# Rows six apart: where 48 placing transfers write, and which queue loads the first expert rows

## The chip, the cores and the metric

One core of a Trainium2 chip runs the kernel. The metric is the time of one execution in microseconds (us), as the device measures it; three executions of the kernel before gave 327.29, 328.48 and 330.12 us, median 328.48. The engines are TensorE (PE; its weight loads are PEld), VectorE (DVE), ScalarE (ACT), GpSimd (POOL) and SyncE (SP), which here does nothing but issue transfers. ACT and POOL issue transfers too; "SPq" and "POOLq" in a profile are the issuing of these. TensorE's clock has two levels, 2.4 and 1.2 GHz; the profile shows them as 1.0 and 0.5.

## The reference

A transformer layer on x of shape (8, 256, 128), with an attention and a mixture of experts that both read the same normalised input:

```
xn  = layernorm(x)
# attention: 16 heads of 8, keys and values from a latent of 32
q   = xn @ W_q;  lat = layernorm(xn @ W_dkv) * gamma + beta
k   = lat @ W_uk;  v = lat @ W_uv
q, k = rope(q), rope(k)                       # rotate the 8 dimensions of a head
a   = softmax(causal(q k^T / sqrt(8))) v @ W_o
# experts: each row goes to the one expert of the largest logit
logits = xn @ Wr + br;  e = argmax(logits);  g = softmax(logits)[e]
f   = g * (gelu(xn @ W1[e] + b1[e]) @ W2[e] + b2[e])
out = x + a + f
```

## The kernel before, in words

The 2048 rows are 16 tiles of 128. The program is written out by hand: each engine has its own list of instructions, and semaphores alone order them. It has four stages.

**Routing (0 to about 35 us).** Rows are normalised and transposed, the latent and the expert logits are computed, and each row is given a slot among 23 slot tiles of 128, sorted by expert. GpSimd then scatters the normalised rows to their slots in HBM, one indirect transfer for each tile (L437), into `xs_dram`.

**Operands of the attention (about 32 to 125 us).** Queries and keys are made in four chunks of 512 rows. Each is rotated, and split into three bf16 parts whose sum is the fp32 value (`part[q][n]`, q = 0 for queries and 1 for keys, n = 0 to 2): the first by ScalarE in `first_parts` (L517), the second by ScalarE in `second_parts` (L522), the third by VectorE in `third_parts` (L750). A score is the sum of six products of parts. So the operand `stk` holds 48 rows for each head: 6 products (index k) times 8 dimensions (index d). Heads of one kind (c = 0) use the partitions 0 to 47, those of the other (c = 1) 64 to 111; partitions 48, 49, 112 and 113 carry a row of ones and the negated maxima. A part has the row 64c + 8d + s for head slot s, so a transfer has to move the heads of one dimension from eight partitions to one: this is `place_part` (L270 to L278), which issues a transfer of 128 KB (64 rows of 2 KB) for each k and c. One call of it places what one part gives. The chunks 0 and 1 are the first half: SP issues their 24 transfers, keys first, and then loads the rows of the first slots. The chunks 2 and 3 are the second half: POOL issues their 24 transfers. ScalarE may not overwrite the parts before they have been placed: at chunk 2 `first_parts` waits for the twelve transfers of the keys, and then for the twelve of the queries (semaphore `placed`). Behind these waits on ScalarE stand the copies and gelus of the experts.

**Experts (about 99 to 219 us).** For each slot tile t: TensorE transposes the rows (`rows_T`, L1052), ScalarE copies them (`copy_xT`, L552), TensorE multiplies with W1 (L1060), ScalarE takes the gelu (L559), TensorE multiplies with W2 (L1070), VectorE adds the bias (L785). Rows are loaded two tiles at a time (`load_slots`, L303, 128 KB) into two buffers, so a load waits for the transposes of two tiles before; W1 of tile t + 4 (322 KB) is loaded once the output of tile t has left (L315). Both come from SP's queue, and so does the store of the outputs (L308). The maxima of the first attention units are computed beside the last twelve tiles.

**Attention (about 212 to 328 us).** 32 units of four heads: scores, exponent, causal mask, values, and at the end of each batch the projection and the sum with x and with the gathered expert outputs. TensorE waits for the second half of the operands when ten units have been scored.

The lines that matter most are the destination of the placing, the wait of the first transposes, and the position of the loads in SP's list:

Of the kernel before, what the change touches and what calls it, by code (L numbers as in the profile page):

```python
# [12 lines left out]
P = 128  # L13
B, S, D = 8, 256, 128
H, HD = 16, 8
# [3 lines left out]
TILES = B * S // P  # L19
# [8 lines left out]
CT = B * S // CHUNKS  # L28
# [5 lines left out]
PARTS = len(Q_PARTS)  # L34
ROWS = PARTS * HD
# [9 lines left out]
def layer_program(nc, x, w_first, w_second, W_o, W1b, W2, ones, out):  # L45
    ctx = ExitStack()
    with ctx:
        def sb(name, shape, dt=F32):
            return ctx.enter_context(nc.sbuf_tensor(name, shape, dt))

        def sem(name):
            return ctx.enter_context(nc.semaphore(name))
# [48 lines left out]
        stk = sb("stk", [P, 2, SLOTS, B * S], BF16)  # L101

        xs = [sb(f"xs{i}", [P, 2, D]) for i in range(2)]
# [28 lines left out]
        xs_dram = nc.dram_tensor("xs_dram", [SLOT_TILES * P, D], F32, kind="Internal").ap()  # L132
# [68 lines left out]
        s_vc = sem("s_vc")  # L201
        s_scat = sem("s_scat")
        xs_loaded = [sem(f"xs_loaded{i}") for i in range(2)]
        xsT_done = sem("xsT_done")
        xsT_copied = sem("xsT_copied")
        pre_done = sem("pre_done")
# [63 lines left out]
        def place_part(engine, q, half, n, ready):  # L270

            engine.wait_ge(ready[q], 2 * half + 2)
            for k, which in enumerate((Q_PARTS, K_PARTS)[q]):
                if which == n + 1:
                    for c in range(2):
                        r = 64 * c + k * HD
                        engine.dma_start(stk[r:r + HD, q, :, half * 2 * CT:(half + 1) * 2 * CT],  # L277
                                         part[q][n][64 * c:64 * (c + 1), :]).then_inc(placed[half][q], 16)  # L278

        block = ctx.enter_context(nc.Block())  # L280

        @block.sync
        def _(sp):
# [6 lines left out]
            for n in range(0, SLOT_TILES, 4):  # L290
                k = min(4, SLOT_TILES - n)
# [8 lines left out]
            def load_slots(i):  # L300

                k = min(2, SLOT_TILES - 2 * i)
                sp.dma_start(xs[i % 2][:, 0:k, :], slot_rows(xs_dram, i, k)).then_inc(xs_loaded[i % 2], 16)  # L303

            def store_y(i):
                k = min(2, SLOT_TILES - 2 * i)
                sp.wait_ge(y_copied, 2 * i + k)
                sp.dma_start(slot_rows(ys_dram, i, k), y_sb[i % 2][:, 0:k, :]).then_inc(y_stored[i % 2], 16)  # L308

            def slot_rows(ap, i, k):  # L310
                return ap[2 * i * P:(2 * i + k) * P, :].rearrange("(k p) d -> p k d", p=P)

            def load_w1(t):
                e = nc.sync.value_load(expert[0:1, t:t + 1], min_val=0, max_val=E - 1)
# [5 lines left out]
            for q in (1, 0):  # L320
                for n, ready in enumerate((first_part, second_part, third_part)):
                    place_part(sp, q, 0, n, ready)
            sp.wait_ge(s_scat, 16 * TILES)
            load_slots(0)
            load_slots(1)

            def place_maxima(m):
                sp.wait_ge(nmT_copied, m + 1)
# [5 lines left out]
            for t in range(SLOT_TILES):  # L334
                i, odd = divmod(t, 2)
# [54 lines left out]
        def _(pool):  # L390
# [45 lines left out]
            for j in range(TILES):  # L436
                pool.indirect_dma_start(out=xs_dram, out_offset=bass.IndirectOffsetOnAxis(slot[:, j:j + 1], 0),  # L437
                                        in_=xn[:, j, :], in_offset=None).then_inc(s_scat, 16)

            pool.memset(v_all_pads[:, :], 0.0).then_inc(s_pad, 1)  # L440
            pool.wait_ge(s_pad, 1)
# [28 lines left out]
            for q in (1, 0):  # L470
                for n, ready in enumerate((first_part, second_part, third_part)):
                    place_part(pool, q, 1, n, ready)
# [388 lines left out]
        def _(pe):  # L861
# [63 lines left out]
            for k in range(4):  # L925
                for c in range(CHUNKS):
                    r = slice(L * c, L * (c + 1))
# [117 lines left out]
                mm(p_den[i], den_rows[:, :], attn_last[:, i * S:(i + 1) * S], start=True, stop=True).then_inc(den_done, 1)  # L1045

            def rows_T(t):
                if t % 2 == 0:
                    pe.wait_ge(xs_loaded[t // 2 % 2], 16 * (t // 4 + 1))
                if t > 0:  # L1050
                    pe.wait_ge(xsT_copied, t)
                tr(p_xsT[:, 0:P], xs[t // 2 % 2][:, t % 2, :], ident[:, :]).then_inc(xsT_done, 1)  # L1052
# [21 lines left out]
            pe.wait_ge(s_expert, 1)  # L1074
            pe.wait_ge(s_vc, 4)
            rows_T(0)
            rows_T(1)
            first_half(0)
            pe.wait_ge(s_w2, 16)
            pe.wait_ge(rot_read[1], 2 * CHUNKS)  # L1080
            for t in range(SLOT_TILES):
                if t + 2 < SLOT_TILES:
                    rows_T(t + 2)
                if t + 1 < SLOT_TILES:
                    first_half(t + 1)
                u, half = divmod(t - (SLOT_TILES - 12), 2)
                if u == 0 and half == 0:
                    for q in range(2):
                        pe.wait_ge(placed[0][q], 16 * 2 * PARTS)
                    pe.wait_ge(s_ones, 32)  # L1090
                if 0 <= u <= AHEAD and half == 0:
                    rest_of_queries(u)
                if 0 <= u < AHEAD and half == 1:
                    first_alone(u)
                second_half(t)
                if u == 2 and half == 1:
                    maxima_T(0)
                if u == 4 and half == 1:
                    pe.wait_ge(nmT_copied, 1)
                    maxima_T(1)  # L1100
# [85 lines left out]
```

## Time and profile before

| | |
|---|---|
| three executions | 327.29, 328.48, 330.12 us |
| the profiled execution | 330.04 us, of which the span of the trace is 328.3 |
| busy: PE, PEld | 197.3 us (60%), 127.0 us (39%) |
| busy: DVE, ACT, POOL | 133.8 us (41%), 113.4 us (35%), 105.2 us (32%) |
| transfers | 27.21 MB, mean 83 GB/s |
| chain that ended last | transfers 30%, PE 29%, issuing on SP 11%, DVE 10%, ACT 8%, POOL 7% |
| of these, by line | xs<-xs_dram 17%, stk<-part 9%, SPq L277 6% |

No engine is busy throughout. The page cuts the span into 40 slices of 8.2 us, and a digit is the busy share in tenths. The chain of waits goes back from the last instruction to what released each one; "DMA xs<-xs_dram" in it is time in which everything that follows waited for a load of slot rows.

### The profile page before, as it was taken

How to read it: one execution, taken by the hardware profiler on the slowest of the kernel's cores; microseconds unless marked ns; L12 is line 12 of the kernel's file. 1: busy time of each engine (PE TensorE's matmuls, PEld its weight loads, DVE VectorE, ACT ScalarE, POOL GpSimd, SP SyncE). 2: the span in 40 equal slices, each digit the busy share in tenths (PEclk: the TensorE clock that was granted, in tenths of full speed). 3: DMA queues.
4: the chain of work that ended last, by engine and by line, in shares of the span. 5: the costliest groups of instructions: out<-in, count | busy, mean ns of one | idle time of the engine just before them, and what ended most of it. 6: DMA issues, size and time to landing. Idle time of an engine off the chain costs nothing.

```text
span 328.3 us, 4969 instructions
## 1 busy us (share of the span) xinstructions
PE 197.3 (60%) x1744; PEld 127.0 (39%) x1744; DVE 133.8 (41%) x312; ACT 113.4 (35%) x227; POOL 105.2 (32%) x189
## 2 busy tenths in 40 slices
PE   0893986200007151602867677888997889889672
PEld 0752432000007151602766565653443444444342
DVE  4838676000005202000002232347766767778124
ACT  2322430001005222300443333245772736646740
POOL 4010776000000409300000000006765577676860
PEclk9999995555555858775789989899997999999997
DMA  7960626555550849998344433200010111111111
GB/s 213 283 179 4 187 81 92 78 70 70 63 64 0 131 79 138 132 109 136 86 141 112 114 112 113 67 25 13 21 30 13 35 41 36 30 42 42 52 44 34
DMA packets 25872, 27.21 MB, mean 83 GB/s; under 512 B 5044, under 2 KB 18484, under 8 KB 25844
## 3 DMA queue, kind: packets, MB, share of 16 engines
q1 hardware_dynamic: 21848, 21.11, 29.7%
q0 software_dynamic: 2944, 5.25, 10.2%
q10 hardware_dynamic: 1056, 0.52, 0.6%
q8 instruction: 15, 0.25, 0.4%
q14 instruction: 9, 0.07, 0.1%
HBM read 15.11 MB, written 5.23 MB: 62 GB/s over the span
## 4 chain that ended last, share of the span: by engine, by line
DMA 30%; PE 29%; SPq 11%; DVE 10%; ACT 8%; POOL 7%; issue 5%; DVEq 0%; POOLq 0%; ACTq 0%
DMA xs<-xs_dram 17%; DMA stk<-part 9%; SPq L277 6%; PE bank L1070 6%; POOL probs_all L454 5%; PE wide L1060 5%; PE bank L1028 3%; ACT probs_all L608 3%; PE bank L936 3%; PE bank L878 2%; DMA rot<-inv_dram 2%; ACT xnT L559 2%; POOL xn L446 2%; PE bank L947 1%; PE bank L1037 1%
## 5 line engine op out<-in xcount | busy, mean ns | idle before, releaser
L454 POOL TENSOR_SCALAR_AFFINE_SELECT probs_all<-probs_all 128x512 f32<-128x512 f32 x64 | 40.9, 663 | 114.9 <-ACT probs_all L608 114.3
L1052 PE MATMUL wide<-ident,xs 128*128 128x128 f32 x23 | 8.5, 371 | 87.3 <-DMA xs<-xs_dram 85.9
L608 ACT ACTIVATE probs_all<-wide 128x1536 f32<-128x1536 f32 x32 | 46.4, 1450 | 38.6 <-PE wide L968 38.2
L765 DVE TENSOR_REDUCE mx<-bank 128x2 f32<-128x512 f32 x64 | 41.1, 683 | 15.9 <-PE bank L947 15.8
L785 DVE TENSOR_TENSOR y_sb<-bank,w 128x128 f32<-128x128 f32 x23 | 6.7, 291 | 95.1 <-PE bank L1070 95.1
L1052 PEld LDWEIGHTS wide<-ident,xs 128*128 128x128 f32 x23 | 4.0, 173 | 91.1 <-DMA xs<-xs_dram 48.2
L277 POOL DMA_DIRECT2D stk<-part x24 | 13.5, 569 | 64.5 <-ACT part L517 51.5
L559 ACT ACTIVATE xnT<-wide,w 128x128 f32<-128x128 f32 x92 | 26.2, 368 | 20.8 <-PE wide L1060 20.8
L1070 PE MATMUL bank<-w,xnT 128*128 x184 | 30.9, 321 | 3.7 <-ACT xnT L559 3.0
L1028 PE MATMUL bank<-probs_all,v_all_pads 128*32 128x128 f32 (+1 forms) x512 | 28.1, 337 | 6.1 <-POOL probs_all L454 5.7
L1060 PE MATMUL wide<-xsT,w 128*128 128x128 f32 x184 | 31.1, 325 | 0.0
L1070 PEld LDWEIGHTS bank<-w,xnT 128*128 128x128 f32 x184 | 27.8, 231 | 6.0 <-issue 6.0
L1060 PEld LDWEIGHTS wide<-xsT,w 128*128 128x128 f32 x184 | 29.3, 241 | 0.1
L552 ACT ACTIVATE xsT<-wide 128x128 f32<-128x128 f32 x23 | 6.4, 277 | 60.8 <-PE wide L1052 60.8
L936 PE MATMUL bank<-causal_neg,ident_b 128*128 128x256 bf16 (+1 forms) x96 | 25.1, 316 | 3.7 <-DVE mx L765 2.1
L743 DVE TENSOR_TENSOR rot<-rot,part 128x512 f32<-128x512 f32 x8 | 5.5, 687 | 45.9 <-ACT part L517 45.9
L517 ACT ACTIVATE part<-rot 128x512 bf16<-128x512 f32 x8 | 5.0, 627 | 54.2 <-DMA stk<-part 46.1
L770 DVE TENSOR_REDUCE mx<-bank 128x4 f32<-128x512 f32 x32 | 21.8, 680 | 0.7 <-PE bank L959 0.5
L437 POOL DMA_INDIRECT xs_dram<-xn,slot x16 | 16.3, 1020 | 12.3 <-DVE slot L717 7.7
L1028 PEld LDWEIGHTS bank<-probs_all,v_all_pads 128*32 128x32 f32 x512 | 13.8, 110 | 16.5 <-POOL probs_all L454 9.2
L968 PE MATMUL wide<-stk 50*128 50x128 bf16 x128 | 17.9, 220 | 1.1 <-ACT probs_all L608 1.0
L959 PE MATMUL bank<-stk 48*128 48x128 bf16 x128 | 18.3, 224 | 0.3
(130 smaller groups left out, 289.9 us busy)
## 6 DMA issues: line engine op xcount, KB each, us to landing
w<-in_W1b SPq DMA_DIRECT2D x23, 322.0 KB, 3.0
stk<-part SPq DMA_DIRECT2D x24, 128.0 KB
stk<-part POOLq DMA_DIRECT2D x24, 128.0 KB, 11.4
xs<-xs_dram SPq DMA_DIRECT2D x11, 128.0 KB, 3.2
ys_dram<-y_sb SPq DMA_DIRECT2D x11, 128.0 KB, 1.9
xs_dram<-probs_all SPq DMA_DIRECT2D x5, 256.0 KB, 7.1
out_rows<-o_sb SPq DMA_DIRECT2D x8, 128.0 KB, 1.9
rot<-inv_dram SPq DMA_DIRECT2D x28, 32.0 KB
```

Source lines behind the costliest of these rows:

```text
L277: engine.dma_start(stk[r:r + HD, q, :, half * 2 * CT:(half + 1) * 2 * CT], part[q][n][64 * c:64 * (c + 1), :]).then_inc(placed[half][q], 16)
L454: pool.affine_select(out=rows, in_=rows, compare_op=ALU.is_ge, fill=0.0, base=0, pattern=[[0, G], [1, P]], channel_multiplier=-1).then_inc ...
L559: ins = nc.scalar.activation(hidT[t % 2][:, c * P:(c + 1) * P], p_pre[t % 2][:, c * P:(c + 1) * P], ACT.Gelu, bias=w1[t % 4][:, F + c:F + ...
L608: nc.scalar.activation(probs[s % 2], p_st[:, :], ACT.Exp, scale=float(HD) ** -0.5).then_inc(exp_done, 1)
L765: v.tensor_reduce(mx[:, pp, 1, c, uu, :], bk.rearrange("p (a n) -> p a n", n=S), AX.X, ALU.max).then_inc(sm_read, 1)
L770: v.tensor_reduce(mx[:, pp, 0, :, uu, :], p_a.rearrange("p (c a n) -> p c a n", c=2, a=2), AX.X, ALU.max).then_inc(sm_read, 1)
L936: mm(bk, ident_b[:, :], causal_neg[:, :].unsqueeze(1).to_broadcast([P, bk.shape[1], P]), start=True, stop=False, skip_group_check=True)
L959: return mm(p_a[:, to:to + P], queries(u, c, a, 0, P, ROWS), keys(u, c, a, 0, ROWS), start=False, stop=(c == 1 and a == 1), skip_group_che ...
L968: return mm(p_st[:, to:to + P], keys(s, c, a, 1, SH), queries(s, c, a, P, S, SH), start=True, stop=True)
L1028: ins = mm(p_o[32 * h:32 * h + 32, q + S - n:q + S], v_pad[g][:, (t * G + h) * VW:(t * G + h + 1) * VW], probs[s % 2][:, lo + k * n:lo + ( ...
L1060: ins = mm(p_pre[t % 2][:, c * P:(c + 1) * P], w1[t % 4][:, c * P:(c + 1) * P], xsT[t % 2][:, :], start=True, stop=True)
L1070: ins = mm(p_y[:, 0:D], hidT[t % 2][:, c * P:(c + 1) * P], w2[:, bass.ds(e * (FC * D) + c * D, D)], start=(c == 0), stop=(c == FC - 1))
```

## The change

Two edits. First, the order of the 48 operand rows: dimension d of product k was row 64c + 8k + d, and is now row 64c + 6d + k. The six rows of a dimension stand together, and the eight rows that one placing transfer writes are six apart (for k = 0 and c = 0: the partitions 0, 6, 12, 18, 24, 30, 36, 42; before: 0 to 7). Queries and keys change alike, so the sum over the 48 rows is the same. Number, size, source and order of the placing transfers stay.

Second, the two loads of the slot tiles 0 to 3 leave SP's list, where they stood behind the 24 placing transfers and the wait for the scatters. POOL issues them, right behind its sixteen scatters and a wait for these, ahead of two steps that clear and fill the value pads. They have semaphores of their own.

```
         xs_loaded = [sem(f"xs_loaded{i}") for i in range(2)]
+        xs_first = [sem(f"xs_first{i}") for i in range(2)]
...
             for k, which in enumerate((Q_PARTS, K_PARTS)[q]):
                 if which == n + 1:
                     for c in range(2):
-                        r = 64 * c + k * HD
-                        engine.dma_start(stk[r:r + HD, q, :, half * 2 * CT:(half + 1) * 2 * CT],
+                        engine.dma_start(stk[64 * c + k:64 * c + ROWS:PARTS, q, :, half * 2 * CT:(half + 1) * 2 * CT],
                                          part[q][n][64 * c:64 * (c + 1), :]).then_inc(placed[half][q], 16)
...
                 for n, ready in enumerate((first_part, second_part, third_part)):
                     place_part(sp, q, 0, n, ready)
-            sp.wait_ge(s_scat, 16 * TILES)
-            load_slots(0)
-            load_slots(1)
...
                 pool.indirect_dma_start(out=xs_dram, out_offset=bass.IndirectOffsetOnAxis(slot[:, j:j + 1], 0),
                                         in_=xn[:, j, :], in_offset=None).then_inc(s_scat, 16)
+
+            pool.wait_ge(s_scat, 16 * TILES)
+            for i in range(2):
+                pool.dma_start(xs[i][:, :, :], slot_rows(xs_dram, i, 2)).then_inc(xs_first[i], 16)
...
             def rows_T(t):
-                if t % 2 == 0:
-                    pe.wait_ge(xs_loaded[t // 2 % 2], 16 * (t // 4 + 1))
+                if t % 2 == 0 and t < 4:
+                    pe.wait_ge(xs_first[t // 2], 16)
+                elif t % 2 == 0:
+                    pe.wait_ge(xs_loaded[t // 2 % 2], 16 * (t // 4))
```

The list of SP around the end of the first half's placing (part1 is of the keys, part0 of the queries; `[waits ...]` names the semaphores), before:

```order
L277 DMA stk<-part0_1 8x8x1024 [waits second_part0]
L277 DMA stk<-part0_1 8x8x1024 x3
L277 DMA stk<-part0_2 8x8x1024 [waits third_part0]
L277 DMA stk<-part0_2 8x8x1024
L303 DMA xs0<-xs_dram 128x2x128 [waits s_scat]
L303 DMA xs1<-xs_dram 128x2x128
L314 TENSOR_LOAD expert [waits y_copied]
```

The same place on SP now:

```order
L277 DMA stk<-part0_1 8x8x1024 [waits second_part0]
L277 DMA stk<-part0_1 8x8x1024 x3
L277 DMA stk<-part0_2 8x8x1024 [waits third_part0]
L277 DMA stk<-part0_2 8x8x1024
L315 TENSOR_LOAD expert [waits y_copied]
```

SP has nothing between its last placing transfer and the wait for the output of the first expert tile. The list of POOL from the scatters to the second half's placing, now:

```order
L435 DMA xs_dram<-xn,slot 2944x128 [waits s_xna,s_zero,s_xn,s_slot]
L435 DMA xs_dram<-xn,slot 2944x128 x15
L440 DMA xs0<-xs_dram 128x2x128 [waits s_scat]
L440 DMA xs1<-xs_dram 128x2x128
L442 MEMSET v_all_pads 128x1024
L445 MEMSET v_all_pads 128x8x8 [waits s_pad]
L445 MEMSET v_all_pads 128x8x8 x3
L277 DMA stk<-part1_0 8x8x1024 [waits first_part1]
L277 DMA stk<-part1_0 8x8x1024 x5
```

The wait for the scatters and the two loads are new here; the pads and the second half's placing stand behind them.

## Rows read from the trace of the kernel before

**Rows 1.** The page, part 2: transfers in 40 slices of 8.2 us.

```profile
DMA  7960626555550849998344433200010111111111
GB/s 213 283 179 4 187 81 92 78 70 70 63 64 0 131 79 138 132 109 136 86 141 112 114 112 113 67 25 13 21 30 13 35 41 36 30 42 42 52 44 34
```

**Rows 2.** Waits: who waited for whom, us in total, times, longest.

```profile
PE wide L1052 <- DMA xs<-xs_dram: 85.9, 11, 39.6
ACT part L517 <- DMA stk<-part: 46.1, 2, 23.4
```

**Rows 3.** Timeline, 50 to 125 us: start, length, instruction, idle time before and releaser.

```profile
70.06 7.05 SPq L303 DMA_DIRECT2D xs<-xs_dram  x2
73.88 0.63 ACT L517 ACTIVATE part<-rot 128x512 bf16<-128x512 f32 x1 [23.38 <-DMA stk<-part]
98.58 0.63 ACT L517 ACTIVATE part<-rot 128x512 bf16<-128x512 f32 x1 [22.69 <-DMA stk<-part]
98.93 0.45 PE L1052 MATMUL wide<-ident,xs 128*128 128x128 f32 x1 [39.57 <-DMA xs<-xs_dram]
100.51 0.26 ACT L552 ACTIVATE xsT<-wide 128x128 f32<-128x128 f32 x1
```

**Rows 4.** Chain of waits, 44 to 110 us: start, length, what.

```profile
46.09 0.84 SPq L277
...
58.35 0.61 SPq L277
...
68.28 30.22 DMA stk<-part
```

**Rows 5.** Transfers, 70 to 98 us: 40 slices of 0.7 us, and SP's queue.

```profile
DMA  5557645555585554554554645555555555554555
GB/s 61 76 50 117 111 50 61 76 53 61 73 146 59 73 50 53 85 50 53 85 53 53 85 50 59 79 53 61 73 53 61 76 50 64 73 59 59 69 50 59
...
q1 hardware_dynamic: 1345, 1.88, 55.4%
```

**Rows 6.** Busy by windows, 38 to 42 us: engines, clock, DMA share, GB/s at the end.

```profile
38.00:42.00 4.00, 4.00 (x5) 1.17 (x4) 2.75 (x5) 3.36 (x7) 3.09 (x4) 1.00 0.84 289
```

**Rows 7.** Chain of waits, 106 to 176 us.

```profile
107.35 0.36 SPq L315
...
107.77 10.73 DMA xs<-xs_dram
...
123.92 8.92 DMA xs<-xs_dram
...
137.97 16.05 DMA xs<-xs_dram
...
159.04 0.36 SPq L315
...
165.57 0.36 SPq L315
```

**Rows 8.** Transfers, GpSimd's queue: 106 to 119, 119 to 134, 134 to 155 us.

```profile
q0 software_dynamic: 480, 0.79, 40.5%
...
q0 software_dynamic: 466, 0.77, 32.9%
...
q0 software_dynamic: 974, 1.59, 69.7%
```

**Rows 9.** Timeline of POOL, 25 to 240 us.

```profile
52.90 1.08 POOL L437 DMA_INDIRECT xs_dram<-xn,slot  x1 [0.30 <-issue]
...
106.92 3.46 POOL L277 DMA_DIRECT2D stk<-part  x6 [51.50 <-ACT part L517]
...
125.59 7.76 POOL L277 DMA_DIRECT2D stk<-part  x14 [0.56 <-DVE part L750]
```

**Rows 10.** From issue to landing: line L277, then tile xs from 155 to 220 us.

```profile
DMA to landing us min/median/max: 4.4/11.4/21.0
...
DMA to landing us min/median/max: 1.8/2.9/3.2
```

More of the change, by code:

```diff
@@ L275, in place_part, with slot_rows @@
                     for c in range(2):
-                        r = 64 * c + k * HD
-                        engine.dma_start(stk[r:r + HD, q, :, half * 2 * CT:(half + 1) * 2 * CT],
+                        engine.dma_start(stk[64 * c + k:64 * c + ROWS:PARTS, q, :, half * 2 * CT:(half + 1) * 2 * CT],
                                          part[q][n][64 * c:64 * (c + 1), :]).then_inc(placed[half][q], 16)
+        def slot_rows(ap, i, k):
+            return ap[2 * i * P:(2 * i + k) * P, :].rearrange("(k p) d -> p k d", p=P)
         block = ctx.enter_context(nc.Block())
@@ L308, in store_y @@
                 sp.dma_start(slot_rows(ys_dram, i, k), y_sb[i % 2][:, 0:k, :]).then_inc(y_stored[i % 2], 16)
-            def slot_rows(ap, i, k):
-                return ap[2 * i * P:(2 * i + k) * P, :].rearrange("(k p) d -> p k d", p=P)
             def load_w1(t):
```

## The prediction

> **What bounds the kernel now.** Start with the transfers in slices [rows 1]. From the seventh slice (49 us) to the twelfth (98 us) the DMA digits stand at 5 and 6, yet only 63 to 92 GB/s move; slices two and five moved 283 and 187. From the fourteenth to the nineteenth (107 to 156 us) the digits are 8 and 9, once 4, at 79 to 138 GB/s. The engines that move the data are occupied and deliver little. Now the waits [rows 2]: TensorE waits 85.9 us for slot rows, once for 39.6 us, and ScalarE 46.1 us for placing transfers. The timeline of the first of these stretches [rows 3] shows which wait ends last. SP starts the two slot loads only at 70.06 us, behind its 24 placing transfers. TensorE gets the first rows at 98.93. But ScalarE was released at 98.58 only, from its wait for the placed queries, and the copy that TensorE's result needs (L552, at 100.51) stands behind that. So two waits end together, and **an earlier load alone would save nothing**: the queries' placing holds ScalarE to 98.58. The chain [rows 4] says the same: issue after issue of L277 from 46.09, and then 30.22 us of placing.
>
> In the second stretch the chain goes through three loads of slot rows, of 10.73, 8.92 and 16.05 us [rows 7], while a load takes 2.9 us later [rows 10]. The second half's placing runs beside them, issued by POOL from 106.92 and 125.59 [rows 9].
>
> **Why the placing is slow.** In the slices of 0.7 us from 70 to 98 us [rows 5] the rate stands at 50 or 53 GB/s in 14 of 40 and never below. A floor that is met so often looks like one transfer alone that runs against a fixed limit; it goes higher where two transfers overlap, or where the slot loads bring in other engines (digits 6 and 7). SP's queue took 55.4% of 16 engines for 28 us, 248 engine-us, for 1.88 MB: 7.6 GB/s for each engine at work. From 38 to 42 us, when transfers wrote to all 128 partitions, the share was 0.84 at 289 GB/s [rows 6]: 289 / (0.84 x 16) = 21.5 GB/s for each. So it isn't the engine that limits; what the placing has of its own is that eight engines write into eight neighbouring rows. The Trainium skill (SBUF — State Buffer, section "Door 1: The DMA port swizzle") says that a port of 27.2 GB/s serves four neighbouring partitions and the four that are 32 further on. By it eight neighbours have two ports, an estimate of 54 GB/s, and the trace agrees with its 50 and 53.
>
> **The change, part by part.**
>
> 1. *First half, 24 transfers on SP.* They took 46.09 to 98.58 us, 52.5 us or 2.19 each (60 GB/s for 131 KB). With rows six apart no two neighbours are written by one transfer. The rate isn't in the trace, so I bound it. Upper end: eight engines at 21.5 GB/s, 172 GB/s, 0.76 us each. Lower end: no more than twice the floor, 106 GB/s, 1.24 us each. I take 128 GB/s, three quarters of the upper end and 1.02 us, since the writes now resemble those of rows 6 more than those of rows 5, but all eight rows still lie in 48 partitions. With 1.8 us for the first (the shortest landing of a transfer of this size or less in rows 10), the queries are placed at 46.1 + 1.8 + 23 x 1.02 = 71.4 us; ends 65.4 and 76.4. SP needs (58.35 - 46.09) / 16 = 0.77 us for an issue where it isn't held up [rows 4], so its last is issued at 63.8 and landed at 65.6 at best: no further bound. Gain **27.2 us** (22.2 to 33). By the skill's port rule alone two of the eight rows of a transfer share one port (for k = 0 the partitions 6 and 36), an estimate of 32 KB / 27.2 GB/s = 1.2 us each, and the sum would stand at the lower end.
>
> 2. *The loads of the slots 0 to 3, now on POOL.* POOL's last scatter is issued by 54.0 us [rows 9]. Its wait and two loads follow; POOL's own direct transfers needed 4.4 to 21.0 us to land, 11.4 in the middle [rows 10], amid slow placing. With 2 to 4 us for the scatter, the rows are there at 62 to 79 us, 69 in the middle. They are needed at 71.4 + (100.51 - 98.58) = 73.3. Cost 0, at worst 6; gain 0 beyond part 1, though without this edit the loads would land behind the placing as before, so it keeps them from being the next wait. The pads that now wait with POOL are covered by 51.5 us of idle time before 106.92. SP loses two issues (7.05 us) which nothing behind them needed. Nothing else is queued there until the first expert output.
>
> 3. *Second half, 24 transfers on POOL.* The three pairs of tiles from 107.35 to 159.04 took 51.7 us; the next pair, undisturbed, took 6.5 (159.04 to 165.57) [rows 7]. So 32 us are excess; 35.7 - 3 x 2.9 = 27 of them are the three loads' delay. POOL's queue occupied 0.405 x 13 x 16 + 0.329 x 15 x 16 + 0.697 x 21 x 16 = 397 engine-us for 3.15 MB [rows 8], 7.9 GB/s each: the same slowness. At 16 GB/s, the rate of part 1 for an engine, it is 197; the 200 that are saved are 12.5 us of all sixteen engines. That is the lower end, since the expert weights that share the engines should go faster too. The upper end is all 27. I take the middle, **20 us**. What doesn't come back is the time POOL needs for issuing (7.76 us for 14).
>
> Sum: the profiled execution took 330.04 us (span 328.3, and 1.7 around it); 330.0 - 27.2 - 20 = **283 us**, with the ends 330 - 33 - 27 = 270 and 330 - 22.2 - 12.5 = 295. The median of the executions is 328.48, half a per cent lower, which these bounds take in.
>
> **Rivals.** (a) *Only the first half gains.* POOL's transfers also compete with weights and outputs, and if the loads' delay is the queueing behind 24 transfers and not their slowness, the 51.7 us stay: 330 - 27 = 303. For it: 322 KB of weights stand ahead of each load on SP's queue. Against: 7.9 GB/s for each engine, the figure of the first half.
>
> (b) *The placing isn't limited by where it writes.* If a transfer of eight rows is slow because only eight engines work on it, nothing changes but the loads' place, worth 98.93 - 98.58 = 0.3: 329.7. For it: the digits near 5, eight of sixteen. The skill (DMA: Bandwidth & Descriptors, section "Why a DMA increments its semaphore by 16 and not by 1") says that the number of engines follows from the outer sizes of both sides; they are 8 and 64 before and after, so the eight would stay, and the trace's share agrees with eight. Against: 7.6 GB/s for an engine that reaches 21.5.
>
> (c) *Slower.* Writing rows with a step could cost an engine more for each row than it saves; no row shows such a transfer of this size. It decides from the point where 24 transfers take longer than 52.5 us. At 50 GB/s, the lowest slice of rows 5, they would take 63: +10.5, and the 397 engine-us of the second half grow by a fifth, 79 / 16 = +5: 345. Against: eight engines for eight rows means that each engine writes to one partition as before, and sees no step.
>
> **How the numbers follow.** Forecast (270 to 295): 0.76. Faster still, if the waits' ends also bring TensorE's matmuls back from half clock: 0.07. Rival (a), 303: 0.08. Rival (b), 329.7: 0.06. Rival (c): 0.03. The range, 269 to 303, leaves out (b), (c) and most of the 0.07, 0.16 in all. About 1% is what a measurement here can tell from no change: faster 0.76 + 0.07 + 0.08 = 0.91, within 0.06, slower 0.03.
>
> **What would show it.** Part 1 is right if ScalarE's second wait for placing ends at 65 to 77 us, and the slices of that stretch show 106 to 172 GB/s; at 53 rival (b) holds. Part 2 is right if the first transposes on TensorE come before that; if they come later and ScalarE's copy waits for them, the loads are the new wait. Part 3 is right if the loads of the second stretch land within 4 to 7 us; at 9 to 16 it is rival (a). The prediction is wrong above all if the source side, 64 rows read by eight engines, has a limit of its own just above 53 GB/s, which the trace cannot show.

## The result

The changed kernel takes **288.13 us** (median of four, 286.19 to 290.96) where the kernel before takes 328.06 on the same chip: a ratio of 0.8755, 95% interval 0.8688 to 0.8821. The profiled execution took 290.96 us, the longest of the four; its span is 289.2.

The page's slices of the changed kernel (40 slices of 7.2 us), which answer to [rows 1]:

```profile
DMA  7991073553072991444342320001101111111211
GB/s 192 327 218 34 20 228 90 158 183 122 0 210 79 262 226 47 130 127 127 87 125 64 112 74 19 24 12 24 33 23 41 30 35 32 35 33 34 60 45 39
```

The long plain of 5s and 6s at 63 to 92 GB/s is now four slices (43 to 72 us) at 90 to 183, and the 8s and 9s of the second stretch are one 7 and two 9s at 210 to 262. Its waits, against [rows 2]:

```profile
PE wide L1056 <- DMA xs<-xs_dram: 33.5, 10, 6.7
ACT part L519 <- DMA stk<-part: 19.1, 2, 10.6
```

85.9 us have become 33.5, and 46.1 have become 19.1. The timeline of the first stretch, against [rows 3]:

```profile
58.91 1.52 POOL L440 DMA_DIRECT2D xs<-xs_dram  x2 [4.97 <-DMA xs_dram<-xn,slot]
...
61.02 0.63 ACT L519 ACTIVATE part<-rot 128x512 bf16<-128x512 f32 x1 [10.57 <-DMA stk<-part]
...
63.92 0.45 PE L1056 MATMUL wide<-ident,xs 128*128 128x128 f32 x1 [4.60 <-DMA xs<-xs_dram]
71.57 0.63 ACT L519 ACTIVATE part<-rot 128x512 bf16<-128x512 f32 x1 [8.54 <-DMA stk<-part]
...
73.49 0.26 ACT L554 ACTIVATE xsT<-wide 128x128 f32<-128x128 f32 x1
```

ScalarE's wait for the keys ends at 61.02 us (73.88 before) and that for the queries at **71.57** (98.58). The slot rows are there at 63.92; the copy that uses them comes at 73.49, right behind ScalarE's wait. How the placing runs in this stretch is seen in the transfers from 61 to 71 us (slices of 0.25 us):

```profile
DMA  3443895555454455645555455455455544311110
GB/s 90 115 107 98 270 287 180 180 197 172 148 164 164 156 188 189 172 156 180 188 180 172 180 197 180 164 180 172 156 180 197 188 188 172 131 74 57 49 41 25
```

The digits are 5 as in [rows 5], so still about eight engines; but from 62.5 to 69 us they move 148 to 197 GB/s, where 50 to 85 stood in nearly all slices there. That is some 22 GB/s each, the rate that [rows 6] gave for an engine that isn't hindered (21.5). The second stretch in the chain of waits, against [rows 7]:

```profile
80.29 0.34 SPq L316
...
80.68 6.13 DMA xs<-xs_dram
...
92.22 5.20 DMA xs<-xs_dram
...
103.69 6.61 DMA xs<-xs_dram
...
115.30 0.36 SPq L316
```

The three loads take 6.13, 5.20 and 6.61 us (10.73, 8.92 and 16.05 before), and the three pairs of tiles 35.0 us (51.7). GpSimd's queue in the transfers from 77 to 130 us, against [rows 8]:

```profile
q0 software_dynamic: 1920, 3.15, 25.9%
```

That is 0.259 x 53 x 16 = 220 engine-us for 3.15 MB, 14.3 GB/s for each engine at work. Of the time, 27.1 us came from the first stretch (107.35 to 80.29) and 16.7 from the second. From there to the end, where both kernels do the same, it is 173.9 us against 169.3: 4.6 of the 43.7 are missing again. Windows over that part show where (engines' busy times, granted clock, DMA share, GB/s). First the kernel before: the last two tiles, the last 20 us, and the sum of all windows from 159.0 us on:

```profile
212.00:221.00 9.00, 7.37 (x61) 5.31 (x59) 3.31 (x9) 4.27 (x12) 0.00 (x0) 1.00 0.05 15
...
308.00:328.30 20.30, 10.70 (x123) 6.83 (x116) 7.39 (x10) 7.05 (x11) 9.08 (x14) 0.89 0.16 45
sum 169.30, PE 133.37 PEld 82.13 DVE 84.92 ACT 81.52 POOL 67.51; mean PE 13.34 PEld 8.21 DVE 8.49 ACT 8.15 POOL 6.75
```

and the changed kernel, about the same stretches and the sum from 115.3 us on:

```profile
169.00:178.00 9.00, 8.33 (x45) 6.12 (x46) 0.89 (x2) 3.09 (x11) 0.00 (x0) 0.62 0.02 7
...
269.00:289.20 20.20, 12.75 (x128) 7.87 (x120) 7.58 (x10) 7.09 (x11) 9.54 (x14) 0.76 0.16 46
sum 173.90, PE 138.74 PEld 85.11 DVE 85.62 ACT 81.50 POOL 67.74; mean PE 13.87 PEld 8.51 DVE 8.56 ACT 8.15 POOL 6.77
```

For the same instructions TensorE is busy 5.4 us longer in all, the others hardly: the granted clock was 0.62 and 0.76 of full speed in these stretches, where it had been 1.00 and 0.89. The windows are cut by time and hold not quite the same instructions (45 matmuls against 61 in the first pair); over the whole part the granted clock was 0.90 against 0.94. This part varies from execution to execution: in the profiled ones of the twelve runs below, the one with the old placing included (172.5), it lasted 172 to 178 us. What of the 4.6 us is more than that spread can't be told. The medians here differ by 39.9 us; on the chips of `r1_changed` and `r2_changed` below they differ by 42.6 and 43.6.

### The profile page after: what moved, and what is told of

The parts are those of the page before. It is cut to its first block, busy times and chain, and to the rows that moved or that the text cites. A ratio compares the mean times of both kernels' runs of the same rounds, so it can differ in the third digit from the quotient of the medians.

```text
span 289.2 us, 4969 instructions
## 1 busy us (share of the span) xinstructions
PE 203.3 (70%) x1744; PEld 131.1 (45%) x1744; DVE 134.6 (47%) x312; ACT 113.4 (39%) x227; POOL 107.0 (37%) x191
## 4 chain that ended last, share of the span: by engine, by line
PE 30%; DMA 25%; DVE 16%; SPq 13%; ACT 7%; issue 4%; POOL 3%; DVEq 0%; POOLq 0%; ACTq 0%
DMA xs<-xs_dram 12%; PE bank L1074 7%; PE wide L1064 7%; SPq L277 7%; DMA rot<-inv_dram 6%; DVE mx L767 3%; DMA inv_dram<-inv 3%; SPq L362 3%; POOL probs_all L456 3%; PE bank L880 3%; PE bank L938 2%; PE bank L1030 2%; ACT probs_all L610 2%; ACT xnT L561 2%; DMA stk<-part 2%
## 5 line engine op out<-in xcount | busy, mean ns | idle before, releaser
L456 POOL TENSOR_SCALAR_AFFINE_SELECT probs_all<-probs_all 128x512 f32<-128x512 f32 x64 | 39.5, 643 | 109.3 <-ACT probs_all L610 108.7
L1056 PE MATMUL wide<-ident,xs 128*128 128x128 f32 x23 | 8.7, 378 | 42.9 <-DMA xs<-xs_dram 33.5
L1074 PE MATMUL bank<-w,xnT 128*128 x184 | 32.1, 329 | 3.4 <-ACT xnT L561 2.8
L1064 PE MATMUL wide<-xsT,w 128*128 128x128 f32 x184 | 33.4, 342 | 0.0
L1030 PE MATMUL bank<-probs_all,v_all_pads 128*32 128x128 f32 (+1 forms) x512 | 29.2, 348 | 3.9 <-POOL probs_all L456 3.5
L1064 PEld LDWEIGHTS wide<-xsT,w 128*128 128x128 f32 x184 | 31.6, 258 | 0.2 <-issue 0.2
L1074 PEld LDWEIGHTS bank<-w,xnT 128*128 128x128 f32 x184 | 28.7, 238 | 6.3 <-issue 6.3
L277 POOL DMA_DIRECT2D stk<-part x24 | 13.5, 568 | 26.9 <-ACT part L519 18.0
L448 POOL DMA_INDIRECT xn<-ys_dram,slot x16 | 16.5, 1030 | 2.3 <-issue 0.3
L895 PE MATMUL bank<-latT,w_more 32*128 32x512 f32 x16 | 13.1, 965 | 4.2 <-DVE rot L736 3.5
```

What stands on the lines that cost most here:

```text
L277: engine.dma_start(stk[64 * c + k:64 * c + ROWS:PARTS, q, :, half * 2 * CT:(half + 1) * 2 * CT], part[q][n][64 * c:64 * (c + 1), :]).then_ ...
L456: pool.affine_select(out=rows, in_=rows, compare_op=ALU.is_ge, fill=0.0, base=0, pattern=[[0, G], [1, P]], channel_multiplier=-1).then_inc ...
L1030: ins = mm(p_o[32 * h:32 * h + 32, q + S - n:q + S], v_pad[g][:, (t * G + h) * VW:(t * G + h + 1) * VW], probs[s % 2][:, lo + k * n:lo + ( ...
L1064: ins = mm(p_pre[t % 2][:, c * P:(c + 1) * P], w1[t % 4][:, c * P:(c + 1) * P], xsT[t % 2][:, :], start=True, stop=True)
L1074: ins = mm(p_y[:, 0:D], hidT[t % 2][:, c * P:(c + 1) * P], w2[:, bass.ds(e * (FC * D) + c * D, D)], start=(c == 0), stop=(c == FC - 1))
```

## The experiments

Two theories had to be told apart from their rivals. One is that the speed of the placing is the whole gain and the place of the loads nothing. The other is what makes it slow: that several engines write to the same few neighbouring partitions at a time.

**Each edit alone, and each half alone** (four kernels on one chip; the kernel before took 332.29 us there).

`e1_six_only`: the destination of the changed kernel in the kernel before, whose loads stay on SP.

```
-                        r = 64 * c + k * HD
-                        engine.dma_start(stk[r:r + HD, q, ...
+                        engine.dma_start(stk[64 * c + k:64 * c + ROWS:PARTS, q, ...
```

> Rows six apart in both halves, the two first slot loads still on SP behind the placing (the first edit alone). Theory (the placing's speed is everything, the loads' place nothing): the loads are issued at about 67 us, right behind the last placing transfer, and land by 73, when ScalarE is free at 71 to 73; the time is that of the changed kernel plus 0 to 1.5 us, 288 to 291. Rival (the loads' place carries part of the gain, since on SP's queue they land some 6 us or more behind the placing): 293 to 300, with the first transposes on TensorE at 77 us or later and ScalarE's copy waiting for them.

It took 285.42 us, ratio 0.8575 (0.8511 to 0.8639). That is less than the theory's 288 to 291. The loads leave at 66.89 us, and TensorE has their rows at 71.76, as the theory had it.

`e2_loads_only`: the changed kernel with the destination of before.

```
-                        engine.dma_start(stk[64 * c + k:64 * c + ROWS:PARTS, q, ...
+                        r = 64 * c + k * HD
+                        engine.dma_start(stk[r:r + HD, q, ...
```

> The two first slot loads on GpSimd, the rows of a transfer neighbours as before (the second edit alone). Theory: the first transposes come at about 65 to 80 us, but ScalarE is released by the queries' placing at 97 to 98.6 as before, so the time stays at 327 to 329. Rival (the loads' place is part of the gain): 315 to 324. Rival (GpSimd's loads take turns with the placing on the same transfer engines and hold it up): over 330.

It took 332.22 us, ratio 1.003 (0.9965 to 1.0095): no difference. The timeline shows the theory's wait:

```profile
65.07 1.52 POOL L441 DMA_DIRECT2D xs<-xs_dram  x2 [10.91 <-DMA xs_dram<-xn,slot]
...
99.89 0.63 ACT L520 ACTIVATE part<-rot 128x512 bf16<-128x512 f32 x1 [23.24 <-DMA stk<-part]
```

The loads leave at 65 us, and ScalarE still waits to 99.89 for the queries. With slow placing the scatters land 6 us later too (65.07 against 58.91).

`e3_six_first_half` and `e4_six_second_half`: the changed kernel, with six apart in one half only.

```
+                        r = slice(64 * c + k, 64 * c + ROWS, PARTS) if half == 0 else slice(64 * c + k * HD, 64 * c + (k + 1) * HD)
+                        engine.dma_start(stk[r, q, ...
```

(for the other, `half == 1`).

> The changed kernel, but with neighbouring rows again in the second half's 24 transfers (GpSimd's); the first half stays six apart. Theory (the halves gain separately, 27 us and 17): ScalarE's second wait ends at about 71.6, the three loads of the second stretch take 9 to 16 us again, and the time is 328 - 27 = 301, within 298 to 305. Rival (the loads' delay is queueing behind weights and outputs, not the placing's speed): 288 to 291.

> The changed kernel, but with neighbouring rows again in the first half's 24 transfers (SP's); the second half stays six apart. Theory: ScalarE's second wait ends at about 98 us, the three loads of the second stretch take 5 to 7 us, and the time is 328 - 17 = 311, within 308 to 314. Rival (the second half's speed matters only because the first half came earlier): 325 or more.

The first took 302.61 us, 0.9116 (0.9059 to 0.9173); the second 316.12 us, 0.9458 (0.938 to 0.9537). That is 2 us above the range expected, but the kernel before was 4 us longer on this chip. The loads of the second stretch in the chain, first half alone:

```profile
80.96 7.01 DMA xs<-xs_dram
...
93.38 8.86 DMA xs<-xs_dram
...
107.41 16.28 DMA xs<-xs_dram
```

and second half alone:

```profile
98.65 0.64 ACT part L520
...
107.27 4.94 DMA xs<-xs_dram
...
117.62 5.06 DMA xs<-xs_dram
...
128.34 6.61 DMA xs<-xs_dram
```

Each half has its own gain: 8.8% and 5.4%, 14.3% together, and both at once gave 14.25% on this chip (e1, which differs from both also by its loads on SP). Rival (a) of the prediction is out: the loads' delay came from the placing's slowness, not from the queue.

**How far apart?** (three kernels on one chip, beside the changed kernel).

`r1_changed`: the changed kernel.

> The changed kernel again, beside the three others on one chip, so that they can be set against it. All theories: 0.86 to 0.88 of the kernel before. If the first edit alone, measured at 0.8575, is really faster than both edits, this ratio stays at or above 0.87; if the difference was that of the chips, it falls to 0.86.

It took 285.83 us, 0.8736 (0.8661 to 0.8812). By the test set down here that spoke for a real advantage of the first edit alone; `r3_six_only` below, on one chip with `r2_changed`, shows none.

`e5_two_apart`: another order of the rows.

```
+                        r = slice(64 * c + k // 2 * 16 + k % 2, 64 * c + (k // 2 + 1) * 16, 2)
```

> The changed kernel with another order of the 48 rows: the eight rows of a transfer are two apart (0, 2 to 14, then 1, 3 to 15, and so on), so that two of every four neighbouring partitions are written by one transfer, and not four as before or one as now. Theory (what counts is how many of the eight fall on the same few neighbouring partitions; four gave 50 to 53 GB/s): twice that, 106 GB/s where one transfer runs alone, 1.24 us each; ScalarE's second wait ends at 74 to 78 us instead of 71.6, and the whole takes 4 to 10 us more than the changed kernel. Rival (only writing to direct neighbours is slow, any step cures it): the same as the changed kernel within 2 us, and slices near 180 GB/s. Rival (what counts is how far the eight rows spread, 15 partitions here against 42): 80 GB/s or less, second wait at 82 us or later, over 12 us more.

It took 288.98 us, 0.8867 (0.8777 to 0.8958), 3 us more than the changed kernel, with intervals that overlap. In the first stretch there was no difference at all: ScalarE's second wait ended at 71.23 us (71.11 in `r1_changed`), and the transfers from 61 to 69 us read

```profile
GB/s 307 348 205 92 103 62 102 123 143 154 154 113 143 133 143 143 164 174 195 133 195 184 154 184 195 195 143 205 195 164 164 215 195 174 195 205 164 225 184 205
```

after the first 3 us at 133 to 225 GB/s, far above 106. My theory, twice the floor, fell; "any step cures it" stood.

`e6_four_apart`: a third order.

```
+                        r = slice(64 * c + k, 64 * c + 32, 4) if k < 4 else slice(64 * c + 32 + k - 4, 64 * c + ROWS, 2)
```

> The changed kernel with a third order of the 48 rows: four apart for the products 0 to 3 (partitions 0 to 31, no two rows of a transfer among the same four neighbours), two apart for the products 4 and 5 (partitions 32 to 47). Theory (at six apart the placing already runs at the eight engines' own rate, as the slices near 180 GB/s of the changed kernel suggest, so there is nothing left to gain from the order): within 2 us of the changed kernel, second wait of ScalarE at 70 to 73. Rival (the pairs of rows that still meet at six apart cost time): second wait at 66 to 69, 3 to 6 us less.

287.48 us, 0.878 (0.8706 to 0.8855), second wait ended at 71.31: no difference to six apart. This order of the rows has nothing to give beyond six apart.

`e9_same_places_in_a_row` asked why two apart was as good. It is e5 with the queries' twelve transfers in another order:

```
+            for c in range(2):
+                for k in (0, 1, 4, 5, 2, 3):
+                    r = 64 * c + k // 2 * 16 + k % 2
+                    sp.dma_start(stk[r:64 * c + (k // 2 + 1) * 16:2, 0, :, 0:2 * CT],
+                                 part[0][Q_PARTS[k] - 1][64 * c:64 * (c + 1), :]).then_inc(placed[0][0], 16)
```

> Rows two apart as tried before, and SP issues the queries' twelve transfers of the first half in another order: the six of c = 0 and then the six of c = 1, and within these the four that write the same sixteen partitions, or those 32 further on, in a row. Two apart was as fast as six apart; this tells why. Theory (two engines that meet at the same neighbouring partitions do halve each other, but in the order keys-c-alternating they drift apart by a transfer and then write to different places; now the next transfers are at the same place and drifting doesn't help): the slices of the queries' stretch fall from 180 to about 106 GB/s, ScalarE's second wait ends at 74 to 77 us instead of 71.2, the whole is 3 to 6 us more. Rival (two engines at the same neighbouring partitions don't hinder each other at all, four do): 71 to 72 us and 180 GB/s as before.

It took 297.79 us, 0.8978 (0.8884 to 0.9071), where the changed kernel had 0.8694 on that chip. The second wait ended at 76.66 us; this line and the transfers from 61 to 75 us read

```profile
76.66 0.63 ACT L526 ACTIVATE part<-rot 128x512 bf16<-128x512 f32 x1 [13.48 <-DMA stk<-part]
...
DMA  8597556354644554455545554655555455455643
GB/s 228 123 193 164 105 94 117 70 100 99 135 76 99 135 111 100 123 117 100 99 94 140 140 129 94 117 94 105 105 94 94 94 94 111 100 146 135 135 94 70
```

The same transfers, the same bytes, the same engines: from 133 to 225 GB/s down to mostly 94 to 146. The floor is met often at 94 to 100, with three slices at 70 or 76 below it, and that is about twice the 50 of [rows 5]. This fits engines that hinder each other when they meet at neighbouring partitions. Two apart would escape it in the old order because consecutive transfers go to different places, and the engines get out of step. That they get out of step is inferred from the two rates; no row shows a single engine. The new order also changes the reading side: six transfers in a row read the 64 partitions of c = 0, where e5 takes turns between c = 0 and c = 1. No run holds that side fixed, so its share in the slowdown stays open. The Trainium skill (SBUF — State Buffer, section "Door 1: The DMA port swizzle") says that one port serves four neighbouring partitions and the four that are 32 further on; by it eight rows two apart reach four ports, an estimate of 109 GB/s, and the 94 to 100 agree with it roughly. In e5's order the measured rates stand above that estimate. Of the 10.6 us by which it is slower than the changed kernel on that chip (287.18), 5.4 are this wait (76.66 against 71.27); the three pairs of tiles took 2.1 us longer (35.95 against 33.88), and the rest isn't accounted for.

**What bounds the first stretch now.**

`e8_queries_on_pool`: six apart, loads on SP, and half of the placing moved to GpSimd.

```
 @ sync: only the keys
+            for n, ready in enumerate((first_part, second_part, third_part)):
+                place_part(sp, 1, 0, n, ready)
 @ gpsimd: behind the scatters
+            for n, ready in enumerate((first_part, second_part, third_part)):
+                place_part(pool, 0, 0, n, ready)
```

> Rows six apart; the two first slot loads on SP as before the change; SP places only the keys of the first half, and GpSimd places the queries' twelve parts, behind its scatters. Theory (with rows six apart the first half is bound by the eight engines that SP's transfers of eight rows use, while GpSimd's transfers reach all sixteen): the queries are issued from 54 to 61 us beside the end of the keys and placed at 62 to 66 instead of 71.6, 6 to 9 us less than the changed kernel. Rival (the first half is bound by what is written or read in the operands, whoever issues it): within 2 us of the changed kernel. Rival (GpSimd's issuing is the new bound): queries placed at 68 or later.

287.57 us, and its four executions (283.47 to 290.03) lie on both sides of the 285.83 of `r1_changed`: no gain, as the first rival had it. All placing transfers were issued by 60.8 us, yet the waits ended at 68.21 (keys) and 71.73 (queries); behind these lines the transfers from 61 to 71 us:

```profile
68.21 0.63 ACT L517 ACTIVATE part<-rot 128x512 bf16<-128x512 f32 x1 [17.70 <-DMA stk<-part]
71.73 0.63 ACT L517 ACTIVATE part<-rot 128x512 bf16<-128x512 f32 x1 [1.51 <-DMA stk<-part]
...
DMA  7999799999999999899797455645532332122100
GB/s 180 255 148 156 179 217 271 215 227 248 211 179 216 191 259 219 170 227 209 138 142 127 107 137 189 146 97 107 117 86 64 84 90 59 43 66 49 35 10 6
```

From 61 to 65 us nearly all sixteen engines are busy, but at some 210 GB/s, less than 15 each; then the rate falls away while a few finish. More engines did not make it faster. The Trainium skill (DMA: Bandwidth & Descriptors, section "Issuing engines are not separate DMA queues") says that issuing transfers from several engines at once saves only the time of issuing them; the end at 71.73 us, no earlier, agrees. What holds sixteen engines to 15 GB/s each was not found.

`r2_changed` and `r3_six_only`, five rounds on one chip, settled the price of the loads' move, on which e1 and the first result disagreed by 2%.

> The changed kernel for the third time, in five rounds beside the first edit alone on the same chip. All theories: 0.865 to 0.88 of the kernel before.

> The first edit alone again (rows six apart, the two first slot loads on SP). Theory (the second edit is worth nothing while ScalarE's wait for the queries' placing ends last, and 0.8575 beside 0.8755 was the difference of two chips): within 1% of the changed kernel on this chip. Rival (GpSimd's two loads cost something): 1.5 to 2% less than the changed kernel again.

287.18 us, 0.8694 (0.8648 to 0.874), against 287.51 us, 0.8707 (0.8649 to 0.8765): no difference. In r3 the timeline shows why SP's loads don't come too late:

```profile
66.72 1.10 SPq L302 DMA_DIRECT2D xs<-xs_dram  x2
70.62 0.63 ACT L516 ACTIVATE part<-rot 128x512 bf16<-128x512 f32 x1 [7.60 <-DMA stk<-part]
71.09 0.45 PE L1051 MATMUL wide<-ident,xs 128*128 128x128 f32 x1 [11.38 <-DMA xs<-xs_dram]
...
72.55 0.26 ACT L551 ACTIVATE xsT<-wide 128x128 f32<-128x128 f32 x1
```

The rows land at 71.09, just before ScalarE is free to copy them at 72.55.

`e10_more_room` takes ScalarE's wait away, by room for all four chunks:

```
-        part = [[sb(f"part{q}_{i}", [P, 2 * CT], BF16) for i in range(3)] for q in range(2)]
+        part = [[sb(f"part{q}_{i}", [P, CHUNKS * CT], BF16) for i in range(3)] for q in range(2)]
...
-                if chunk == 2:
-                    act.wait_ge(placed[0][q], 16 * 2 * PARTS)
-                to = chunk % 2 * CT
+                to = chunk * CT
```

(the same on VectorE, and `place_part` reads the columns of its half).

> The changed kernel with room for all four chunks in the parts (12 KB more for each partition), so that ScalarE and VectorE no longer wait for the first half's placing before they write chunk 2. Theory (ScalarE's wait for the queries' placing, to 71.6 us, is what ends last, and the slot rows, there at 64, stand behind it): the first copy on ScalarE comes at 64 to 65 us instead of 73.5 and the experts start 8 to 9 us earlier; since their loads then meet the end of the first half's placing on SP's queue, 4 to 8 us of this are kept: 280 to 284 where the changed kernel takes 288. Rival (the expert stretch is bound by the transfers as a whole, first and second half's placing included, so it only waits later): within 2 us of the changed kernel, with the slot loads 9 us longer in sum.

It took **280.73 us**, 0.8475 (0.8401 to 0.8549), beside 287.18 and 0.8694 of the changed kernel on that chip: faster than both. The timeline, and behind it the loads in the chain:

```profile
58.30 1.52 POOL L440 DMA_DIRECT2D xs<-xs_dram  x2 [4.07 <-DMA xs_dram<-xn,slot]
...
64.50 0.45 PE L1052 MATMUL wide<-ident,xs 128*128 128x128 f32 x1 [7.79 <-DMA xs<-xs_dram]
64.98 0.28 ACT L552 ACTIVATE xsT<-wide 128x128 f32<-128x128 f32 x1 [6.49 <-PE wide L1052]
...
72.47 5.00 DMA xs<-xs_dram
...
82.56 3.95 DMA xs<-xs_dram
...
92.89 7.74 DMA xs<-xs_dram
```

The first copy comes at 64.98 us instead of 73.19 (in `r2_changed`), and the three loads sum to 16.7 us, no more than the 17.0 there. Here GpSimd's early loads may well matter, as on SP's queue they would stand behind placing that is issued to 67 us. That combination wasn't run, so this isn't shown.

## Why the prediction was right, and where it was not

The forecast was 283 us, with 269 to 303; 288.13 came.

- *What bounds the kernel* held: an earlier load alone saves nothing (e2, 1.003), and ScalarE's wait for the queries ends last (e10).
- *Part 1*, queries placed at 71.4 us: 71.57. **The sum met, its terms did not.** I took 1.02 us a transfer throughout, 128 GB/s. The keys' twelve took 46.04 to 61.02, 1.25 us each, and the queries' 61.02 to 71.57, 0.88 each, with slices of 148 to 197 GB/s, in part above even my upper end of 172. The keys went at my lower end (1.24); scatters run beside them to 58.9 us, but that this is the cause is only argued. Two errors cancelled, and that 71.4 was met so closely is luck. The reading side, named as what could make the forecast wrong above all, is unchanged and set no limit near 53 GB/s.
- *Part 2*, the loads at no cost: r2 and r3 agree. The scatters landed 5 us after the last was issued, where I had 2 to 4, and the rows were there at 63.92, within 62 to 79. But I wrote that without this edit the loads would be the next wait. They were not: on SP they leave at 66.72 and land at 71.09 (r3), 1.5 us before ScalarE is free for the copy.
- *Part 3*, 20 us: it was **mis-sized, 16.7 came**, between the ends of 12.5 and 27. The loads gave 17.8 of the 27 that I took as the upper end (35.7 to 17.9), and the pairs as a whole a little less. The mechanism held: GpSimd's queue took 220 engine-us where the forecast read 397 before and put 197, 14.3 GB/s for each engine and not 16. Above an undisturbed load of 2.9 us each still lose 2.3 to 3.7.
- *The rest of the kernel*, which I took as unchanged, was 4.6 us longer in the profiled execution, by the busy times a matter of TensorE's clock; nor did the clock come back, as the forecast of "faster still" had it. 330.0 - 27.1 - 16.7 + 4.6 is 290.8, the execution that was profiled, to 0.2.
- *The rivals*: (a), 303, is out by e4 and by the loads; (b), no change, is out by the slices, with eight engines at work before and after, as it said; (c), slower, is out by the same. By the port rule of the Trainium skill (SBUF — State Buffer, section "Door 1: The DMA port swizzle") a pair of rows that share a port costs 1.2 us, an estimate, and the sum would stand at the lower end of part 1. The measurement decides: the queries' 0.88 us a transfer is less, and e6, which has no such pair in two thirds of its transfers and four in each of the others, ended within 0.2 us of six apart, so no cost of the pair is seen here.
- *The reason* was too simple. The neighbours within one transfer don't settle it, as e5 and e9 differ in nothing but the order of issue. That what counts is which engines are at the same partitions at the same moment fits both, and is inferred.

## What to carry to other kernels

A transfer that gathers many partitions into a few should write rows that lie apart, which alone took 13 to 14% off here (e1, r3). The order of the transfers can matter too: with rows two apart, taking turns between two places was worth 5.4 us of waiting (e5, e9). Where the digits of the DMA line stand at 5 or 9 and the rate is low, divide the rate by the engines at work and compare it with a stretch where transfers run freely, before you move a transfer to another queue. And when two waits end together, shorten each alone to see which one decides. Here it was ScalarE's; room for its buffer (12 KB for each partition) was worth 6.5 us more, the other queue nothing.

## What was not expected

- Rows two apart run at 133 to 225 GB/s in one order of issue and mostly at 94 to 146 in another (e5, e9).
- Sixteen engines moved the first half's operands no sooner than eight (71.73 against 71.11 us), at less than 15 GB/s each where eight reach 22 (e8).
- The same last part of the kernel lasted 169 to 178 us in fourteen profiled executions, so a difference of 1% in this kernel needs several rounds: the same two kernels stood 2% apart on two chips and within 0.2% in five rounds on one (e1, r2, r3).
